# Gathered attention in a 64-tile kernel: its output norm and residual sum done per tile inside the loop, in place of a second pass

**Profile.** One profiled execution on the slowest core, in us unless ns is written; L12 is line 12 of the kernel. 1 busy time (PEld: TensorE's weight loads), 2 busy tenths in 40 slices (PEclk: granted clock), 3 DMA queues, 4 the chain that ended last, 5 costly groups with the idle time before them and its releaser, 6 DMA issues. The chain is left out here.

```text
span 2308.0 us, 87577 instructions
## 1 busy us (share of the span) xinstructions
PE 1917.2 (83%) x32111; PEld 1457.7 (63%) x32111; DVE 1627.8 (71%) x3515; ACT 1381.3 (60%) x3749; POOL 1076.2 (47%) x1268
## 2 busy tenths in 40 slices
PE   4999978979999799999899851989980593499998
PEld 3777745667777588887666531767760241377776
DVE  5888877857777698888566750766652365499998
ACT  4777775655555466555455520647760367299997
POOL 4666615843333155555677456007767214233332
PEclk9999978999999899999999975999995555599999
DMA  4211102000000120000111001014432230000000
GB/s 114 50 48 48 46 21 55 1 16 15 15 14 14 36 70 0 0 0 0 33 32 33 25 27 47 1 35 134 148 111 69 72 94 22 1 12 14 18 14 19
DMA packets 174353, 87.94 MB, mean 38 GB/s; under 512 B 70892, under 2 KB 168840, under 8 KB 174216
## 3 DMA queue, kind: packets, MB, share of 16 engines
q1 hardware_dynamic: 161576, 62.31, 10.0%
q0 software_dynamic: 7296, 21.38, 3.2%
q10 hardware_dynamic: 5344, 2.43, 0.4%
HBM read 66.13 MB, written 19.93 MB: 37 GB/s over the span
## 5 line engine op out<-in xcount | busy, mean ns | idle before, releaser
L1453 POOL TENSOR_TENSOR L1f_hl<-L1f_h,L1f_hh 128x512 fp32r<-128x512 f32 x128 | 167.2, 1307 | 126.1 <-DVE L1f_hh L1465 126.1
L1414 ACT ACTIVATE L1f_h<-L1f_H,L1f_w_b 128x512 f32<-128x512 f32 x192 | 132.0, 688 | 104.0 <-PE L1f_H L884 97.5
L383 POOL TENSOR_TENSOR L1a_wide<-L1a_flat,head_of_row 128x512 f32<-128x512 f32 x64 | 66.6, 1040 | 200.9 <-ACT L1a_flat L579 158.5
L383 POOL TENSOR_TENSOR L3f_wide<-L3f_flat,head_of_row 128x512 f32<-128x512 f32 x64 | 66.7, 1042 | 190.3 <-PE L3f_S L451 167.9
L1465 DVE CAST L1f_hh<-L1f_h 128x512 fp32r<-128x512 f32 x192 | 128.3, 675 | 31.3 <-ACT L1f_h L1414 30.2
L605 DVE TENSOR_REDUCE L1a_mx<-L1a_S 128x16 f32<-128x1024 f32 x64 | 78.4, 1225 | 81.1 <-PE L1a_S L451 81.1
L605 DVE TENSOR_REDUCE L0a_mx<-L0a_S 128x16 f32<-128x1024 f32 x64 | 78.4, 1225 | 40.1 <-PE L0a_S L451 40.1
L383 POOL TENSOR_TENSOR L0a_wide<-L0a_flat,head_of_row 128x512 f32<-128x512 f32 x64 | 66.5, 1039 | 86.1 <-ACT L0a_xhat L592 78.4
L1709 POOL TENSOR_TENSOR L2f_routed_hl<-L2f_routed_h,L2f_routed_hh 128x512 fp32r<-128x512 f32 x66 | 85.5, 1297 | 30.5 <-ACT L2f_routed_hh L1787 25.8
L1260 ACT ACTIVATE L0f_parts<-L0f_psA,L0f_w_logits 128x128 f32<-128x128 f32 x256 | 73.0, 368 | 37.5 <-PE L0f_psA L1319 37.5
L830 DVE COPY_PREDICATED L2a_weights<-L2a_mask_raw,L2a_S 128x1024 f32<-128x1024 int32 x64 | 86.0, 1343 | 3.7 <-PE L2a_S L746 3.7
(11 more groups left out here) (504 smaller groups left out, 6908.7 us busy)
## 6 DMA issues: line engine op xcount, KB each, us to landing
L0a_mask_raw<-mask SPq DMA_DIRECT2D x256, 32.0 KB
sorted_x<-L1f_zero SPq DMA_DIRECT2D x4, 1408.0 KB, 12.3
L2f_routed_xhat<-sorted_x SPq DMA_DIRECT2D x22, 256.0 KB, 3.8
sorted_y<-L2f_routed_y_out SPq DMA_DIRECT2D x22, 256.0 KB, 4.1
L0a_ctxT<-ctx_T SPq DMA_DIRECT2D x64, 64.0 KB
L1a_ctxT<-ctx_T SPq DMA_DIRECT2D x64, 64.0 KB
L1a_mask_raw<-mask SPq DMA_DIRECT2D x256, 0.1 KB
L2a_ctxT<-ctx_T SPq DMA_DIRECT2D x64, 64.0 KB
```

Source lines behind the costliest of these rows:

```text
L383: pool.tensor_tensor(wide[:, s], flat[:, s, :].rearrange("p (b n) -> p b n", b=B2).unsqueeze(2).broadcast_to([P, B2, 4, S]), c.head_of_row ...
L1414: act.activation(h[:, q % 3, :], psH[:, q % 2, :], ACT.Relu, bias=b1[:, q:q + 1]).then_inc(h_kept, 1)
L1453: pool.tensor_tensor(hl[:, q % 3, :], h[:, q % 3, :], hh[:, q % 3, :], ALU.subtract).then_inc(hl_pool, 1)
```

**Starting point.**

| what | us |
|---|---|
| median of three runs | 2315.14 |
| the profiled execution, its own time | 2310.45 |
| its span, first to last instruction | 2308.0 |
| first gather of the stage is issued | 1730.44 |
| last gather of the stage is issued | 1809.50 |
| last `bn_stats` inside the loop starts | 1933.02 |
| last `bn_stats` of the second pass starts | 1977.60 |

**Computes.**

```python
x = x + _L3_xattn_ref(_layernorm(x, axis=-1), ctx_1024, ctx_1024, mask_BxSxS2_ik1, gamma, beta)

def _L3_xattn_ref(q, k, v, mask, gamma, beta):
    logits = einsum('bsd,btd->bst', q, k) / sqrt(d_k)
    logits = where(mask == 0, NEG, logits)
    attn = softmax(logits, axis=-1)
    x = einsum('bst,btd->bsd', attn, v)
    mu = mean(x, axis=-1, keepdims=True)
    var = mean(square(x - mu), axis=-1, keepdims=True)
    xhat = (x - mu) * rsqrt(var + EPS)
    return xhat * gamma + beta
```

**Change tried.** The second pass goes. Its work is done in the loop, on tiles that the loop has finished:

- DVE makes the scales of the outputs per group of 16 tiles (`GO`) with the same Newton steps that serve x, now in a class `RootScales`: 17 small instructions on 128x16 numbers, spread over turns 36, 37 and 38 behind the group's first tile.
- In turn u+39 ACT normalises tile u of the output, but for every fourth tile, which DVE does.
- POOL's program is now written by turns too. It issues the gathers 24 turns ahead (`AHEAD`), adds beta to four tiles in turn u+16, and in turn u+43 multiplies four tiles with gamma and adds them to x (the add was DVE's).
- DVE takes the new `bn_stats` in turn u+44, as the last step of the turn. DVE runs 45 turns past the last tile's first, ACT 40; before it was 21 and 20.
- The statistics of the attention outputs lie in a small ring (`os`), so that `c.stats` can take the new ones. The blocks and the scales pass that stood behind the loop are gone, with ACT's 64 normalisations in a `Fori` loop.

PE's and SP's instructions are the same, in the same order.

```diff
+class RootScales:
...
+    def moments(self, dve, u, n):
+        mean_e, m2_e, mean_o, m2_o = (self.stats[:, :, j] for j in (1, 2, 4, 5))
+        wait(dve, self.made, n)
+        dve.tensor_tensor(self.diff, mean_e, mean_o, ALU.subtract).then_inc(self.step, 1)
+        dve.tensor_tensor(self.var, m2_e, m2_o, ALU.add).then_inc(self.step, 1)
+        dve.tensor_tensor(self.mean, mean_e, mean_o, ALU.add).then_inc(self.step, 1)
+        if self.den is not None:
+            den = self.den(u)
+            dve.scalar_tensor_tensor(out=self.den_eps, in0=den, scalar=self.eps, in1=den, op0=ALU.mult, op1=ALU.mult
+                                     ).then_inc(self.step, 1)
+
...
+    def squared(self, dve, n, k):
+        self.behind(dve, n, 4 + 3 * k)
+        dve.scalar_tensor_tensor(out=self.diff, in0=self.root, scalar=-0.5, in1=self.root, op0=ALU.mult, op1=ALU.mult
+                                 ).then_inc(self.step, 1)
...
+    def shift(self, dve, u, n):
+        self.behind(dve, n, 13)
+        dve.scalar_tensor_tensor(out=self.nmr(u), in0=self.mean, scalar=-0.5, in1=self.rstd(u), op0=ALU.mult,
+                                 op1=ALU.mult).then_inc(self.made, 1)
...
-    GR = 8
-    LAST = 20
+    GR, GO = 8, 16
+    LAST, AHEAD = 20, 24
...
-            xs, tmp = sb("x_stats", [P, GR, 6]), sb("x_tmp", [P, 4, GR])
+            xs, tmp = sb("x_stats", [P, GR, 6]), sb("x_tmp", [P, 5, GR])
+            os, o_tmp = sb("o_stats", [P, GO, 6]), sb("o_tmp", [P, 5, GO])
+            o_rstd, o_nmr = sb("o_rstd", [P, NT]), sb("o_nmr", [P, NT])
...
+            of_x = RootScales(name + "_x", sems, xs, tmp, groups(c.rstd, GR), groups(c.nmr, GR), scales_made,
+                              1.0 / (P * scale * scale), EPS / (scale * scale))
+            of_o = RootScales(name + "_o", sems, os, o_tmp, groups(o_rstd, GO), groups(o_nmr, GO), o_scales,
+                              1.0 / P, EPS, lambda u: o_all[:, u:u + GO, P])
...
             @block.gpsimd
             def _(pool):
                 pool.memset(v[:, :, :, P:P + 1], 1.0).then_inc(ones_made, 1)
-                for t in range(NT):
-                    n = t // GR
-                    if t % GR == 0 and n >= 2:
-                        pool.wait_ge(gathered[n % 2], 16 * GR * (n // 2))
-                    pool.indirect_dma_start(r.xhat[:, t, :], None, r.sorted_y,
-                                            bass.IndirectOffsetOnAxis(ap=r.place[:, t:t + 1], axis=0)
-                                            ).then_inc(gathered[n % 2], 16)
-                pool.wait_ge(x_stats, NT)
-                for u in range(0, NT, GT):
-                    pool.wait_ge(xhat_made, u + GT)
-                    x4 = c.x[:, u:u + GT, :]
-                    pool.tensor_tensor(x4, x4, beta.unsqueeze(1).broadcast_to([P, GT, P]), ALU.add
-                                       ).then_inc(x_based, 1)
-                pool.wait_ge(x_based, NT // GT)
+                for i in range(-AHEAD, NT + 44):
+                    for t, q in at(i, -AHEAD):
+                        n = t // GR
+                        if t % GR == 0 and n >= 2:
+                            pool.wait_ge(gathered[n % 2], 16 * GR * (n // 2))
+                        pool.indirect_dma_start(r.xhat[:, t, :], None, r.sorted_y,
+                                                bass.IndirectOffsetOnAxis(ap=r.place[:, t:t + 1], axis=0)
+                                                ).then_inc(gathered[n % 2], 16)
+                    for u, n in four_at(i, 16):
+                        pool.wait_ge(xhat_made, u + GT)
+                        x4 = c.x[:, u:u + GT, :]
+                        pool.tensor_tensor(x4, x4, beta.unsqueeze(1).broadcast_to([P, GT, P]), ALU.add
+                                           ).then_inc(x_based, 1)
+                    for u, n in four_at(i, 43):
+                        pool.wait_ge(o_normed, (n + 1) * (GT - 1))
+                        pool.wait_ge(o_normed_dve, n + 1)
+                        x4, o4 = c.x[:, u:u + GT, :], o_all[:, u:u + GT, 0:P]
+                        pool.tensor_tensor(o4, o4, gamma.unsqueeze(1).broadcast_to([P, GT, P]), ALU.mult
+                                           ).then_inc(o_scaled, 1)
+                        pool.wait_ge(o_scaled, n + 1)
+                        pool.wait_ge(x_based, n + 1)
+                        pool.tensor_tensor(x4, x4, o4, ALU.add).then_inc(x_new, 1)
 
...
-                for i in range(NT + LAST):
+                for i in range(NT + 40):
...
+                    for u, s in at(i, 39):
+                        if u % GT == GT - 1:
+                            continue
+                        wait(act, o_scales, u // GO + 1)
+                        act.activation(o_all[:, u, 0:P], o_all[:, u, 0:P], ACT.Identity, bias=o_nmr[:, u:u + 1],
+                                       scale=o_rstd[:, u:u + 1]).then_inc(o_normed, 1)
...
-                for i in range(NT + LAST + 1):
+                for i in range(NT + 45):
...
+                        of_x.moments(dve, u, n)
+                    for u, n in group_at(i, 36, GO):
+                        wait(dve, o_stats, u + GO)
+                        of_o.moments(dve, u, n)
+                    for which, lag, size in ((of_x, 9, GR), (of_o, 37, GO)):
+                        for u, n in group_at(i, lag, size):
+                            which.squared(dve, n, 0)
+                    for which, lag, size in ((of_x, 10, GR), (of_o, 38, GO)):
+                        for u, n in group_at(i, lag, size):
+                            which.refined(dve, u, n, 1)
...
                     for u, s in at(i, 20):
                         wait(dve, o_kept, u + 1)
-                        dve.bn_stats(c.stats[:, u, :], o_all[:, u, 0:P]).then_inc(o_stats, 1)
...
+                        dve.bn_stats(os[:, u % GO, :], o_all[:, u, 0:P]).then_inc(o_stats, 1)
...
-                dve.wait_ge(o_stats, NT)
-        layernorm_scales(c, name + "_o", sems, o_all[:, :, P])
-        with ExitStack() as ctx:
-            normed, scaled, summed = sems(name + "_normed"), sems(name + "_scaled"), sems(name + "_summed")
-            stats2 = sems(name + "_stats2")
-            block = ctx.enter_context(nc.Block())
-
-            @block.scalar
-            def _(act):
-                with act.Fori(0, NT) as t:
-                    act.activation(o_all[:, t, 0:P], o_all[:, t, 0:P], ACT.Identity, bias=c.nmr[:, bass.ds(t, 1)],
-                                   scale=c.rstd[:, bass.ds(t, 1)]).then_inc(normed, 1)
-
-            @block.gpsimd
-            def _(pool):
-                for u in range(NT // GT):
-                    o4 = o_all[:, u * GT:u * GT + GT, 0:P]
-                    pool.wait_ge(normed, (u + 1) * GT)
-                    pool.tensor_tensor(o4, o4, gamma.unsqueeze(1).broadcast_to([P, GT, P]), ALU.mult
-                                       ).then_inc(scaled, 1)
-
-            @block.vector
-            def _(dve):
-                with dve.Fori(0, NT // GT) as u:
-                    o4 = o_all[:, bass.ds(u * GT, GT), 0:P]
-                    x4 = c.x[:, bass.ds(u * GT, GT), :]
-                    dve.wait_ge(scaled, u + 1)
-                    dve.tensor_tensor(x4, x4, o4, ALU.add).then_inc(summed, 1)
-                    dve.wait_ge(summed, u + 1)
-                    for k in range(GT):
-                        dve.bn_stats(c.stats[:, u * GT + k, :], c.x[:, u * GT + k, :]).then_inc(stats2, 1)
-                dve.wait_ge(stats2, NT)
+                    for u, s in at(i, 39):
+                        if u % GT < GT - 1:
+                            continue
+                        wait(dve, o_scales, u // GO + 1)
+                        dve.tensor_scalar(o_all[:, u, 0:P], o_all[:, u, 0:P], o_rstd[:, u:u + 1], o_nmr[:, u:u + 1],
+                                          ALU.mult, ALU.add).then_inc(o_normed_dve, 1)
+                    for u, s in at(i, 44):
+                        wait(dve, x_new, u // GT + 1)
+                        dve.bn_stats(c.stats[:, u, :], c.x[:, u, :]).then_inc(x_new_stats, 1)
+                dve.wait_ge(x_new_stats, NT)
+
```

More of the change, by code:

```diff
@@ L1882, in at, with group_at, four_at @@
                     yield i - lag, (i - lag) % RING
-            def group_at(i, lag):
-                if 0 <= i - lag < NT and (i - lag) % GR == 0:
-                    yield i - lag, (i - lag) // GR
+            def group_at(i, lag, size=GR):
+                if 0 <= i - lag < NT and (i - lag) % size == 0:
+                    yield i - lag, (i - lag) // size
+            def four_at(i, lag):
+                if 0 <= i - lag < NT and (i - lag) % GT == 0:
+                    yield i - lag, (i - lag) // GT
             def turns(u):
@@ L2022, in _ @@
                                                  op0=ALU.mult, op1=ALU.add).then_inc(x_summed, 1)
-                    for u, n in group_at(i, 8):
-                        wait(dve, x_step, 16 * n + 3)
```

(37 more changed lines are left out.)

106 lines of the change are left out of this document (59 added, 47 removed).

**Estimate beforehand.** PE was taken to bound the steady loop, with other limits in the stage's other parts. From the profiled 2310.45 us, -19 - 10 + 9 - 26 = -46 gave 2264 us, range 2243 to 2292.

**Effect.** Faster: a run takes 1.8% less time than it did.

The changed kernel takes 2268.68 us (median of four runs, 2267.93 to 2270.66), the kernel before 2313.14 (the three runs above and a fourth): a ratio of 0.9817, with a 95% interval of 0.9804 to 0.983. The ratios here are estimated from all runs of both kernels, so they can differ by 0.001 from the quotient of the two medians. The profiled execution took 2267.95 us, its span is 2266.2, against 2310.45 and 2308.0 before: 41.8 us less of span. The prediction was 2264, in a range of 2243 to 2292.

The account below looks back on a forecast made before the run.

Parts of the forecast that it names:

- (a): Start of the gathered attention: fewer gathers in the first run, so late signals clear sooner and tile 6 comes earlier, -19 us.
- The 19 spread gathers at nothing: Steady loop: the other 19 gathers, four to four turns, disturb no engine and cost 0 us.
- rival 3: Loop: spread gathers hold signals up as the burst did, 65 us on top, 2329 us; decides from 11.6 a block; chance 0.06.
- (b): After the steady loop: the 14 back-to-back beta adds on POOL that slow DVE go away, -10.1 us.
- (c): Turns 43 to 63: new work in the loop lets POOL's gamma, sum and beta delay DVE, +9 us.
- nothing left over: Loop: DVE's new work brings it to 1.67 us of a 1.707 us turn, so POOL's hold on it shows.
- (d): End of the stage: the 45.6 us second pass goes and a 19 us tail takes its place, -26 us.
- that head-of-line wait: Loop: DVE's last step waits for POOL's sum, with the next turn's work queued behind it; covered by 0.87 us.

Follow-up runs that it names:

- e1: The changed kernel with all 64 gathers issued first, as before the change, and nothing else undone: 2285.21 us, ratio 0.9889 to the kernel before.
- e2: The changed kernel with each gather waiting for the weighted sum of x of the tile twelve earlier: 2248.75 us, ratio 0.9739 to the kernel before.
- e6: The changed kernel with its 64 gathers replaced by plain loads of the same bytes, issued by SP: 2221.57 us, ratio 0.9614 to the kernel before.
- e4: The changed kernel with DVE's normalisation of every fourth tile three turns earlier in DVE's order: 2267.18 us, ratio 0.9818 to the kernel before.

**Why the prediction was right.**

The time came 4.7 us above the number, because errors of both signs met. Against the forecast the terms below are off by -3.8, +8.2, +0.6, -6.3, +3.8 and +4.2, together +6.7; the stage's earlier start, which the change did not make, gives 3.0 back. That so little is left is luck.

- **(a), the shorter burst:** right in kind, sized at -19, measured -22.8, and e1, e2 and e6 show the cause. POOL stopped where it should (the 45th gather's end, 1784.8, is 1787.8 by the clock of before, for 1788). By the rule weighed there (the Trainium skill, "SBUF — State Buffer", section "Who interferes with whom": DMAs don't contend with compute engines, PE and ACT wait on nobody) this term was 0 and the time 2283. The kernel ran at 2268.7, and at 2285 where e1 took the term away. The rule speaks of ports, and a late signal is not one.
- **The 19 spread gathers at nothing:** this step failed, by 8.2 us (e1). The cover named for it was that DVE ran unhindered through the first twenty gathers. It did not carry over: blocks of four, in a loop where every engine waits for another's signal each turn, make one late signal of some 3 us per block. That is rival 3's mechanism, at some 2 us a block on top (43.95 us for the five, in place of 5 x 6.83), where 11.6 would have been needed to decide. Why the first twenty did no harm was not tried.
- **(b), the beta burst:** -9.4 with what term (c) costs in the same turns, for -10.1.
- **(c), POOL beside DVE:** +9 forecast, 2.7 measured. The price per block was right (7.9 us more work on DVE, 8.6 forecast). What failed was "nothing left over": DVE's load without it is 28.8 / 21 = 1.37 us a turn, not 1.67. The added rows overlap, so their durations overstate them: bn_stats of 0.28 us start 0.2 us apart, small steps of 0.17 start 0.1 apart (1910.71 and 1910.81). And of the outputs' sets of small steps (18 in a set, not 17) only one falls in these 21 turns, in 52 to 54. Two statistics in DVE's timeline of the change, at the loop's end:

```profile
1909.54 0.28 DVE L2110 BATCH_NORM_STATS2 L3a_o_stats<-L3a_o_all 128x6 f32<-128x128 f32 x1
1909.73 0.28 DVE L2158 BATCH_NORM_STATS2 ln_stats<-x_all 128x6 f32<-128x128 f32 x1
```

- **(d), the tail:** 19 forecast from the last output in SBUF, 23.4 measured from there (45.6 less 19 is 26.6; the sum took 26). Of the difference 3.9 are DVE's order (e4). The text looked for that head-of-line wait in the loop, where 0.87 us cover it, and not in the tail, where nothing does.
- **Left out:** POOL's wind-up behind a block with indirect DMAs, +4.2. POOL had not been last; the change made it last.

**What to carry to other kernels.**

When work is moved to an engine so that it ends a stage, count what that engine does behind its last instruction: it was hidden as long as another was later. A cover measured in one stretch (twenty gathers without harm) need not hold in another, so ask what slack the new place has. And add durations from starts, not from rows that overlap.
